# DLRM tower on one core: nine tables looked up on TensorE instead of six, their bf16 parts by truncation, and a new order of the tile work

## The chip, the cores and the metric

One core of one Trainium2 chip runs the whole kernel as one launch. The metric is the device time in microseconds (us); lower is better. Engines are TensorE (PE; its weight loads are PEld), VectorE (DVE), ScalarE (ACT), GpSimd (POOL) and SyncE (SP).

## The reference

For a batch of 512 samples there are 26 embedding tables of 128 columns (nine of 1000 rows, the others of 1250, 12500 and 125000) and a dense vector of 128 numbers.

```python
e = stack([tbl_n[ids[:, n]] for n in range(26)], axis=1)      # 512 x 26 x 128
combined = concat([dense[:, None, :], e], axis=1)             # 512 x 27 x 128
interactions = einsum('bfd,bgd->bfg', combined, combined)     # 27 x 27 per sample
z = concat([dense, interactions[:, iu, ju]], axis=1)          # the 351 pairs above the diagonal
h = relu(concat([z, dense]) @ W_top1 + b_top1)                # 607 -> 512
h = relu(h @ W_top2 + b_top2)                                 # 512 -> 256
y = h @ W_top3                                                # 256 -> 1
```

All of it is fp32.

## The kernel before

The batch is cut into four tiles of 128 samples. Each sample needs a 27 x 27 gram matrix of its 27 vectors, and the tower needs the 351 pairs of it. `cols` holds, for each tile and each sample, the 27 vectors as columns (embedding dimension on the partitions, 32 slots per sample).

**Two ways fill `cols`.** The first `RESIDENT` tables of 1000 rows (six before) are looked up on PE. A table is loaded whole (8 chunks of 125 rows); VectorE makes a one-hot matrix of 125 x 512 for each chunk (`one_hot`, L494), and PE multiplies table chunk by one-hot (`look_up`, L251). To keep fp32 the table is split into three bf16 parts whose sum is the value: ScalarE rounds (`high` L409, `middle` L417), VectorE subtracts (`residue` L503, `low` L509). So one lookup is 3 parts x 8 chunks = 24 matmuls of 512 columns, accumulated in one PSUM bank; ScalarE copies the result into `cols` (`copy_found`, L423). Every other table is gathered: GpSimd issues one indirect DMA per table and tile, each of 128 rows (L229, 4 tiles x 20 tables = 80), in order of the tiles; PE transposes the gathered rows in groups of four (`transposes`, L242), and ScalarE or VectorE copies each group into `cols` (`copy_group`, L377), the two by turns, since there are two PSUM banks for the groups.

**Then each tile s passes stages 0 to 6** (`stage`, L328): 256 matmuls of 28 columns (`gram_of`, L270), a transpose on VectorE that puts each sample's gram on one partition (L488) and a copy of its needed half (L492), three PE transposes of the pairs (`turn_pairs`, L280), a copy by ScalarE (L401), layer 1 (its dense part L298, its pairs part L303), layer 2 (L316) and layer 3 (L325), with relus between. Layers 2 and 3 of tile s-1 stand beside the gram of tile s. Transposes of tile s+1 are put between stages by `beside_stage`. The dense part of layer 1 reads its moving operand out of `cols` with a step of 32 elements.

The order of each engine is written out by hand; engines meet through semaphores. SP's queue issues the tables and, after the first lookup, the weights. PE runs eight matmuls on the identity (L354) before the first lookup. Nothing runs on GpSimd but a few constants and the gathers, whose only wait is for the ids.

## Time and profile before

| what | value |
|---|---|
| median of 3 runs | 128.76 us (128.23 to 130.53) |
| profiled execution, device time | 129.04 us |
| profiled execution, span of the core | 127.2 us |
| mean granted clock of TensorE in it | 0.893 |
| PE busy | 100.1 us (79%) |
| PE weight loads busy | 73.2 us (57%) |
| DVE busy | 56.8 us (45%) |
| ACT busy | 40.4 us (32%) |
| POOL busy | 79.5 us (62%) |
| bytes moved | 12.24 MB |

The span runs from the first to the last instruction of the core; the device time is 1.84 us longer in the profiled execution. PE's busy time is modelled from pipelined matmuls, so a busy PE is not a PE at its peak. The mean duration of an instruction is its latency; where instructions of one kind follow each other closely, the pitch (time of a run of them by their count) is what they cost.

### The profile page before, as it was taken

The page shows a single profiled execution, that of the slowest core. Times are in us where ns is not written, and L with a number is a line of the kernel's source. Part 1 is how long each engine was busy: PE and PEld are TensorE (multiplying, and loading weights), DVE is VectorE, ACT ScalarE, POOL GpSimd, SP SyncE. Part 2 cuts the span into 40 slices and gives each one's busy share as a digit, 9 for nine tenths or more (in the row PEclk, how much of TensorE's full clock was granted, in tenths as well). Part 3 has the DMA queues.
Part 4 walks back from the last instruction along what each step waited for, and adds up shares of the span by engine and source line. Part 5 has one row for each costly group of instructions (what it writes and reads, how often), then busy time and mean ns, then how long its engine had stood idle before and what let it go on. Part 6 is the DMA issues. An engine that isn't in the chain of part 4 may idle for free.

```text
span 127.2 us, 3381 instructions
## 1 busy us (share of the span) xinstructions
PE 100.1 (79%) x1488; PEld 73.2 (57%) x1488; DVE 56.8 (45%) x112; ACT 40.4 (32%) x64; POOL 79.5 (62%) x87
## 2 busy tenths in 40 slices
PE   5679999999999966799949574197998272949893
PEld 5523545454555555699737363197877162949691
DVE  3098769999999330604009231030533031007112
ACT  4156399877345140043200413010303200400121
POOL 3878878887778877777787877777787872000000
PEclk9999999999999999559999999755699955589999
DMA  2999999789932112122121212122221211000000
GB/s 61 245 269 281 262 246 230 216 252 270 224 103 62 44 46 66 50 59 61 48 61 48 62 44 62 45 63 54 54 61 46 63 41 41 0 5 5 0 0 1
DMA packets 6148, 12.24 MB, mean 96 GB/s; under 512 B 2075, under 2 KB 2075, under 8 KB 6134
## 3 DMA queue, kind: packets, MB, share of 16 engines
q1 hardware_dynamic: 3574, 6.79, 20.1%
q0 software_dynamic: 2560, 5.25, 16.0%
q8 instruction: 11, 0.18, 0.6%
q14 instruction: 3, 0.02, 0.1%
HBM read 12.03 MB, written 0.00 MB: 95 GB/s over the span
## 4 chain that ended last, share of the span: by engine, by line
POOL 60%; issue 21%; PE 12%; DMA 3%; POOLq 1%; ACT 0%; DVE 0%
POOL rows L229 60%; PE layer_ps L316 4%; PE layer_ps L292 4%; PE gram L277 3%; DMA rows<-table,ids_sb 2%; DMA ids_sb<-ids 1%; PE layer_ps L325 1%; POOLq L75 1%; PE turned L248 1%; PE layer_ps L286 0%; ACT pairs L401 0%; DVE y L482 0%
## 5 line engine op out<-in xcount | busy, mean ns | idle before, releaser
L229 POOL DMA_INDIRECT rows<-table,ids_sb x80 | 78.7, 984 | 25.4 <-issue 24.1
L261 PE MATMUL gram<-onehot,parts 125*128 125x512 bf16 x144 | 35.0, 403 | 1.8 <-DVE onehot L500 1.8
L261 PEld LDWEIGHTS gram<-onehot,parts 125*128 125x128 bf16 x144 | 14.7, 103 | 20.0 <-issue 3.0
L248 PE MATMUL turned<-identity,rows 128*128 128x128 f32 x80 | 14.4, 315 | 11.1 <-DMA rows<-table,ids_sb 11.1
L382 DVE COPY cols<-turned 128x512 f32<-128x512 f32 x10 | 10.6, 1061 | 22.0 <-PE turned L248 22.0
L382 ACT COPY cols<-turned 128x512 f32<-128x512 f32 x10 | 10.7, 1068 | 30.6 <-PE turned L248 30.6
L277 PE MATMUL gram<-cols 128*32 128x28 f32 x1024 | 14.3, 211 | 6.7 <-issue 6.4
L488 DVE STREAM_TRANSPOSE grams<-gram 128x896 f32<-128x896 f32 x4 | 7.3, 1836 | 26.9 <-PE gram L277 26.9
L248 PEld LDWEIGHTS turned<-identity,rows 128*128 128x128 f32 x80 | 10.7, 160 | 13.4 <-DMA rows<-table,ids_sb 11.9
L277 PEld LDWEIGHTS gram<-cols 128*32 128x32 f32 x1024 | 12.7, 127 | 8.8 <-issue 8.2
L500 DVE TENSOR_SCALAR onehot<-ids,row_number 125x512 bf16<-125x512 f16 x48 | 14.9, 378 | 4.0 <-ACT ids L407 4.0
L292 PE MATMUL layer_ps<-pairs,w1p 126*128 126x128 f32 x96 | 14.5, 307 | 2.2 <-ACT pairs L401 2.2
L292 PEld LDWEIGHTS layer_ps<-pairs,w1p 126*128 126x128 f32 x96 | 13.4, 220 | 3.1 <-ACT pairs L401 2.9
L316 PE MATMUL layer_ps<-h,w2s 128*128 128x128 f32 x64 | 11.2, 325 | 0.3 <-issue 0.2
L316 PEld LDWEIGHTS layer_ps<-h,w2s 128*128 128x128 f32 x64 | 10.1, 236 | 0.8 <-issue 0.4
L512 DVE TENSOR_TENSOR parts<-table,parts 125x512 bf16<-125x512 f32 x12 | 7.9, 692 | 2.0 <-ACT parts L421 1.9
L426 ACT COPY cols<-gram 128x512 f32<-128x512 f32 x6 | 6.4, 1061 | 7.1 <-PE gram L261 7.1
L401 ACT COPY pairs<-layer_ps 126x384 f32<-126x384 f32 x4 | 2.0, 488 | 20.4 <-PE layer_ps L286 20.4
L421 ACT CAST parts<-table 125x512 bf16<-125x512 f32 x12 | 7.1, 619 | 3.8 <-DVE table L507 3.7
L507 DVE TENSOR_TENSOR table<-table,parts 125x512 f32<-125x512 f32 x12 | 7.8, 686 | 0.3 <-ACT parts L415 0.3
L292 PE MATMUL layer_ps<-cols,w1ds 128*128 128x128 f32 x32 | 7.7, 395 | 0.0
L415 ACT CAST parts<-table 125x512 bf16<-125x512 f32 x12 | 7.0, 618 | 2.0 <-DMA table<-table 2.0
(30 smaller groups left out, 43.8 us busy)
## 6 DMA issues: line engine op xcount, KB each, us to landing
table<-table SPq DMA_DIRECT2D x12, 224.0 KB
ids_wide<-small_ids SPq DMA_DIRECT2D x6, 256.0 KB, 5.7
rows<-table,ids_sb POOLq DMA_INDIRECT x80, 3.1
w1p<-w_pairs SPq DMA_DIRECT2D x1, 756.0 KB
w1d<-w_dense SPq DMA_DIRECT2D x1, 512.0 KB, 5.0
w2s<-w SPq DMA_DIRECT2D x1, 512.0 KB, 10.5
table<-table SPq DMA_DIRECT2D x12, 26.0 KB
dense_sb<-dense SPq DMA_DIRECT2D x1, 256.0 KB, 6.2
```

Of the source, the lines that this page charges most:

```text
L229: pool.indirect_dma_start(rows[:, t, n, :], None, tables[n], bass.IndirectOffsetOnAxis(ap=ids_sb[:, t, f - 1:f].bitcast(U32), axis=0)).the ...
L248: last = pe.transpose(turned[:, b, n, :], rows[:, t, f - RESIDENT - 1, :], identity[:])
L261: last = pe.matmul(found_ps[j % 2], parts[:, j % TABLES, part, c, :], onehot[:, j % 2, c, :], start=(part == 0 and c == 0), stop=(part == ...
L277: last = pe.matmul(gram_rows[Q * k:Q * (k + 1), q, 0:G], one, one[:, 0:G], start=True, stop=True)
L292: return pe.matmul(h1_ps[n], weights[:, n * P:(n + 1) * P], rhs, start=start and n % 2 == 0, stop=stop, skip_group_check=True)
L316: last = pe.matmul(h2_ps[m], w2s[:, n, m * P:(m + 1) * P], h1[:, n, :], start=(n == 0), stop=(n == C1 - 1))
L382: copy(cols[:, t, :, f0:f0 + n].rearrange("d b f -> d f b"), turned[:, b, 0:n, :]).then_inc(group_copied[b], 1)
L421: act.copy(parts[:, j % TABLES, 1, cs], table[:, j % TABLES, cs]).then_inc(middle_ready, 1)
L488: dve.transpose(by_sample, by_column).then_inc(gram_turned, 1)
L500: dve.tensor_scalar(onehot[:, j % 2, c, :], ids16[0:VP, j % 2, :], row_number[:, c:c + 1], None, ALU.is_equal).then_inc(onehot_ready, 1)
L507: dve.tensor_tensor(half, half, parts[:, j % TABLES, 0, HALVES[h]], ALU.subtract).then_inc(residue_ready, 1)
L512: dve.tensor_tensor(parts[:, j % TABLES, 2, HALVES[h]], table[:, j % TABLES, HALVES[h]], parts[:, j % TABLES, 1, HALVES[h]], ALU.subtract) ...
```

## The change

- `RESIDENT` goes from 6 to 9: nine tables are looked up, 17 are gathered (68 gathers, five groups per tile, the last with one table).
- The parts are cut off, not rounded. Part 0 is the upper 16 bits of each fp32 word, read in place as bf16 with a step of two; VectorE subtracts it from the table into `rest`, part 1 is the upper half of `rest`, and VectorE subtracts it into `low`, part 2. ScalarE's `high` and `middle` are gone, and each subtraction is one instruction of 1024 elements (two of 512 for the first table).
- The last three tables (6, 7, 8) are looked up in halves: 24 matmuls of 256 columns for tiles 0 and 1, and 24 for tiles 2 and 3. Three of the six halves are placed among the pieces of the work that follows; two stand between and behind the pieces of tile 0's gram.
- Every gram is made in two pieces of 128 matmuls with other work between them; the group transposes of tile s+1 and s+2 stand earlier. ScalarE alone copies the groups that are transposed beside the lookups, and makes all relus of tiles 0 to 2; VectorE's relus stay in the last tile alone.
- Layer 1's dense part reads a new contiguous copy, `dense_t`.
- The last tile's VectorE transpose is done in two pieces and its pairs in three chunks, each with its own halving, PE transpose and ScalarE copy; eight matmuls on the identity (`keep_warm`) are put on PE where it waits there.
- Before the first lookup PE runs 31 narrow and 9 wide matmuls on the identity (before: 8 wide). The first row of ids is loaded by ScalarE's DMA queue. The order in which samples of a tile are stored changes (`Q * k + q`).
- Table buffers go from 3 to 4, one-hot buffers from 2 to 3. The weights no longer wait for the first lookup, but stand behind the last table in SP's queue.

```diff
-RESIDENT = 6
+RESIDENT = 9
+LATE = 3
-WARM = 8
+WARM = 9
+WARM_NARROW = 31
+KEEP = 6
+KEEP_MORE = 2
-TABLES = 3
+TABLES = 4
+HOTS = 3
...
+        last_pairs_ps = [turned[0:PAIRS, 0, 0, :], turned[0:PAIRS, 1, 0, :], pairs_ps[:, 2 * P:3 * P]]
...
+            beside = {2: [(0, 0)], 3: [(0, 1)], 4: [(0, 2)], 5: [(0, 3)], 6: [(0, 4), (1, 0)], 7: [(1, 1)], 8: [(1, 2)]}
...
-                    sp.wait_ge(low_ready, 2 * (j - TABLES + 1))
+                    sp.wait_ge(found, j - TABLES + 1)
...
+            def part_of(j, part, c):
+                b = j % TABLES
+                upper = slice(2 * c * D + 1, 2 * (c + 1) * D, 2)
+                return (table_halves[:, b, upper], rest_halves[:, b, upper], low[:, b, c * D:(c + 1) * D])[part]
...
+            def look_up_half(j, h):
+                if h == 0 and j < RESIDENT - 1:
+                    pe.wait_ge(found_copied, j - 1)
+                for part in range(PARTS):
+                    for c in range(VC):
+                        if h == 0:
+                            wait_for_part(j, part, c)
+                        last = pe.matmul(found_half_ps[h][j - FULL], part_of(j, part, c),
+                                         onehot[:, j % HOTS, c, h * HALF:(h + 1) * HALF],
+                                         start=(part == 0 and c == 0), stop=(part == PARTS - 1 and c == VC - 1))
+                last.then_inc(found, 1)
...
+            def turn_last_pairs(c):
+                pe.wait_ge(gram_halved, TILES + c)
+                pe.transpose(last_pairs_ps[c], halves[:, c * FIRST:(c + 1) * FIRST, :].rearrange("b a s -> b (a s)"),
+                             identity[:]).then_inc(pairs_turned, 1)
...
-                    layer1(n, w1ds, cols[:, t, :, RESIDENT].rearrange("d (q k) -> d k q", k=QUADS), start=True)
+                    if t > 0 and n % 2 == 0:
+                        pe.wait_ge(h1_relued[n // 2], t)
+                    layer1(n, w1ds, dense_t[:, t, :], start=True)
...
+            for _ in range(WARM_NARROW):
+                pe.matmul(turned[0:Q, 1, 0, 0:G], identity[:, 0:Q], identity[:, 0:G], start=True, stop=True)
+            keep_warm(WARM)
             for j in range(RESIDENT):
                 if j == 1:
                     transpose_dense()
-                for k in beside_lookup(j):
-                    transposes(0, k)
-                look_up(j)
+                for t, k in beside_lookup(j):
+                    transposes(t, k)
+                if j < FULL:
+                    look_up(j)
+                else:
+                    look_up_half(j, 0)
+                if j == FULL + 1:
+                    look_up_half(FULL, 1)
+            early, late = range(0, Q // 2), range(Q // 2, Q)
+            transposes(1, 3)
+            transposes(1, 4)
+            pe.wait_ge(found_copied, found_count(RESIDENT - 1, 0))
+            wait_for_tile(0)
+            gram_part(0, early)
+            look_up_half(FULL + 1, 1)
+            gram_part(0, late)
+            look_up_half(FULL + 2, 1)
+            transposes(2, 0)
+            layer1_dense(0)
...
+            transposes(3, 3)
+            layer2(2, [0], range(C1))
+            transposes(3, 4)
+            layer2(2, [1], range(C1))
+            wait_for_tile(LAST)
+            gram_part(LAST, early)
+            layer3(2)
+            layer1_dense(LAST)
+            gram_part(LAST, late)
+            keep_warm(KEEP)
+            turn_last_pairs(0)
+            keep_warm(KEEP_MORE)
+            layer1_last_pairs(0, range(C1 // 2))
+            turn_last_pairs(1)
+            layer1_last_pairs(0, range(C1 // 2, C1))
+            turn_last_pairs(2)
+            for n in range(C1):
+                layer1_last_pairs(1, [n])
+                layer1_last_pairs(2, [n])
...
+            def subtract_upper(j):
+                b = j % TABLES
+                dve.wait_ge(table_landed[j], 32)
+                if j >= TABLES:
+                    dve.wait_ge(found, j - TABLES + 1)
+                for first in first_chunks(j):
+                    words, upper = of_chunks(j, first)
+                    dve.tensor_tensor(rest[0:VP, b, words], table_words[:, b, words], table_halves[:, b, upper],
+                                      ALU.subtract).then_inc(rest_ready, 1)
+                for first in first_chunks(j):
+                    words, upper = of_chunks(j, first)
+                    dve.wait_ge(rest_ready, split_count(j, first))
+                    dve.tensor_tensor(low[:, b, words], rest[0:VP, b, words], rest_halves[:, b, upper],
+                                      ALU.subtract).then_inc(low_ready, 1)
```

## Rows read from the trace of the kernel before

**Rows 1.** Chain that ended last, by time: start us, us, what (whole span).

```profile
88.52 0.94 POOL rows L229
...
104.75 2.52 DMA rows<-table,ids_sb
...
107.31 1.11 PE turned L248 x4
```

**Rows 2.** Page, costliest groups: line, engine, count | busy us, mean ns | idle.

```profile
L500 DVE TENSOR_SCALAR onehot<-ids,row_number 125x512 bf16<-125x512 f16 x48 | 14.9, 378 | 4.0 <-ACT ids L407 4.0
...
L512 DVE TENSOR_TENSOR parts<-table,parts 125x512 bf16<-125x512 f32 x12 | 7.9, 692 | 2.0 <-ACT parts L421 1.9
...
L507 DVE TENSOR_TENSOR table<-table,parts 125x512 f32<-125x512 f32 x12 | 7.8, 686 | 0.3 <-ACT parts L415 0.3
```

**Rows 3.** Timeline, PE, whole span: start us, us, line, names, count [idle before].

```profile
1.52 3.79 PE L354 MATMUL turned<-identity 128*128 128x128 f32 x16 [1.52 <-POOL identity L221]
7.12 8.28 PE L261 MATMUL gram<-onehot,parts 125*128 125x512 bf16 x24 [1.81 <-DVE onehot L500]
...
21.29 5.34 PE L261 MATMUL gram<-onehot,parts 125*128 125x512 bf16 x24
26.48 0.60 PE L248 MATMUL turned<-identity,rows 128*128 128x128 f32 x4
26.91 5.34 PE L261 MATMUL gram<-onehot,parts 125*128 125x512 bf16 x24
...
45.11 2.01 PE L277 MATMUL gram<-cols 128*32 128x28 f32 x149 [0.30 <-issue]
48.97 1.35 PE L277 MATMUL gram<-cols 128*32 128x28 f32 x107 [1.84 <-issue]
...
54.67 3.55 PE L292 MATMUL layer_ps<-pairs,w1p 126*128 126x128 f32 x18
```

**Rows 4.** Timeline, every engine, after the last gather: columns as in rows 3.

```profile
114.31 0.80 PE L277 MATMUL gram<-cols 128*32 128x28 f32 x70 [1.73 <-issue]
...
115.14 1.84 DVE L488 STREAM_TRANSPOSE grams<-gram 128x896 f32<-128x896 f32 x1 [9.70 <-PE gram L277]
...
116.03 1.91 PE L292 MATMUL layer_ps<-cols,w1ds 128*128 128x128 f32 x8
117.02 0.55 DVE L492 COPY halves<-grams 128x378 f32<-128x378 f32 x1
...
117.86 0.60 PE L325 MATMUL layer_ps<-h,vec 128*1 128x128 f32 x4
...
119.50 2.94 PE L292 MATMUL layer_ps<-pairs,w1p 126*128 126x128 f32 x24 [0.57 <-ACT pairs L401]
...
122.29 2.16 PE L316 MATMUL layer_ps<-h,w2s 128*128 128x128 f32 x16
```

**Rows 5.** Timeline, DVE and PE weight loads, first lookup.

```profile
6.22 1.17 DVE L500 TENSOR_SCALAR onehot<-ids,row_number 125x512 bf16<-125x512 f16 x4 [3.98 <-ACT ids L407]
...
12.63 0.15 PEld L261 LDWEIGHTS gram<-onehot,parts 125*128 125x128 bf16 x1 [0.28 <-issue]
...
13.06 1.84 PEld L261 LDWEIGHTS gram<-onehot,parts 125*128 125x128 bf16 x9 [0.28 <-issue]
```

**Rows 6.** Timeline, POOL and DVE, lookup stage.

```profile
24.34 1.78 POOL L229 DMA_INDIRECT rows<-table,ids_sb  x1 [0.30 <-issue]
...
30.17 2.56 DVE L500 TENSOR_SCALAR onehot<-ids,row_number 125x512 bf16<-125x512 f16 x8
30.17 0.94 POOL L229 DMA_INDIRECT rows<-table,ids_sb  x1 [0.30 <-issue]
```

**Rows 7.** Windows, POOL: stretch, busy (x count), PEclk, DMA share, GB/s.

```profile
2.89:43.59 40.70, 31.56 (x30) 1.00 0.80 211
43.59:104.75 61.16, 46.22 (x50) 0.84 0.21 55
```

**Rows 8.** Page, granted TensorE clock in 40 slices of the span, in tenths.

```profile
PEclk9999999999999999559999999755699955589999
```

More of the change, by code:

```diff
@@ L129, in dlrm_tower @@
         dense_landed = sem("dense_landed")
[L130 removed]
+        table_landed = [sem(f"table_landed{j}") for j in range(RESIDENT)]
         row_index_ready = sem("row_index_ready")
@@ L272, in gram_of, with wait_for_tile, gram_part @@
+            def wait_for_tile(t):
                 if t > 0:
                     pe.wait_ge(gram_turned, t)
-                for q in range(Q):
+                for b in range(BANKS):
+                    pe.wait_ge(group_copied[b], uses(t, NG, b))
+            def gram_part(t, qs):
+                for q in qs:
                     for k in range(QUADS):
-                        one = cols[:, t, QUADS * q + k, :]
+                        one = cols[:, t, Q * k + q, :]
                         last = pe.matmul(gram_rows[Q * k:Q * (k + 1), q, 0:G], one, one[:, 0:G], start=True, stop=True)
-                last.then_inc(gram_done, 1)
+                if qs.stop == Q:
+                    last.then_inc(gram_done, 1)
@@ L357, in _ @@
                     transpose_dense()
-                for k in beside_lookup(j):
-                    transposes(0, k)
-                look_up(j)
-            for k in BEFORE_STAGES:
-                transposes(1, k)
-            for s in range(TILES):
-                for k in range(7):
-                    stage(s, k)
-                    for g in beside_stage(s, k):
-                        transposes(s + 1, g)
+                for t, k in beside_lookup(j):
+                    transposes(t, k)
@@ new lines, in _ @@
+            look_up_half(FULL + 2, 1)
+            transposes(2, 0)
+            layer1_dense(0)
+            wait_for_tile(1)
+            gram_part(1, early)
+            pe.wait_ge(found_copied, RESIDENT + LATE)
+            turn_pairs(0)
+            transposes(2, 1)
+            layer1_pairs(0)
+            transposes(2, 2)
+            gram_part(1, late)
+            transposes(2, 3)
+            layer2(0, range(C2), range(C1))
+            transposes(2, 4)
+            layer1_dense(1)
+            pe.wait_ge(cols_zeroed, 1)
@@ new lines, in _ @@
+            wait_for_tile(2)
+            gram_part(2, early)
+            turn_pairs(1)
+            layer3(0)
+            transposes(3, 0)
+            layer1_pairs(1)
+            transposes(3, 1)
+            gram_part(2, late)
+            layer2(1, range(C2), range(C1))
+            layer1_dense(2)
+            turn_pairs(2)
+            layer3(1)
+            transposes(3, 2)
+            layer1_pairs(2)
+            transposes(3, 3)
+            layer2(2, [0], range(C1))
+            transposes(3, 4)
@@ new lines, in _ @@
+            layer2(2, [1], range(C1))
[11 more added lines that the diff above has]
+            turn_last_pairs(2)
+            for n in range(C1):
+                layer1_last_pairs(1, [n])
+                layer1_last_pairs(2, [n])
@@ L465, in _ @@
-            relu_h2(LAST)
+                if j < FULL:
+                    copy_found(j)
+                else:
+                    copy_found_half(j, 0)
+                if j == FULL + 1:
+                    copy_found_half(FULL, 1)
+            both = range(2)
+            copy_groups([(1, 3), (1, 4)])
+            copy_found_half(FULL + 1, 1)
+            copy_found_half(FULL + 2, 1)
+            copy_pairs(0)
+            copy_groups([(2, 0), (2, 1)])
+            relu_h1(0, both)
+            copy_groups([(2, 2), (2, 3)])
@@ new lines, in _ @@
+            relu_h2(0, both)
+            copy_groups([(2, 4)])
+            copy_pairs(1)
+            copy_groups([(3, 0)])
+            relu_h1(1, both)
+            copy_groups([(3, 1)])
+            relu_h2(1, both)
+            copy_pairs(2)
+            copy_groups([(3, 2)])
+            relu_h1(2, both)
+            copy_groups([(3, 3)])
+            relu_h2(2, [0])
+            copy_groups([(3, 4)])
+            relu_h2(2, [1])
+            for c in range(CHUNKS):
+                act.wait_ge(pairs_turned, TILES + c)
+                act.copy(pairs[:, LAST % 2, c, :], last_pairs_ps[c]).then_inc(pairs_copied, 1)
@@ L467, in _, with copy_groups, relu_h1_upper @@
+            relu_h1(LAST, [0])
+            relu_h2(LAST, [0])
         @block.vector
         def _(dve):
-            def relu_h1(t):
+            def copy_groups(groups):
+                for t, k in groups:
+                    if bank(t, k) == 1:
+                        copy_group(dve, dve.tensor_copy, t, k)
+            def relu_h1_upper(t):
                 dve.wait_ge(vec_landed, 16)
@@ L492, in turn_gram, with turn_last_gram, halve_last_gram @@
                 dve.tensor_copy(halves[:], grams[:, 0:F, 1:1 + SHIFTS]).then_inc(gram_halved, 1)
-            def one_hot(j, cs):
+            def turn_last_gram(g0, g1):
+                dve.wait_ge(gram_done, TILES)
+                dve.transpose(by_sample[:, g0:g1], by_column[:, g0:g1]).then_inc(gram_turned, 1)
+            def halve_last_gram(c):
+                dve.wait_ge(gram_turned, TILES + (c > 0))
+                dve.wait_ge(pairs_turned, LAST)
+                part = slice(c * FIRST, (c + 1) * FIRST)
+                dve.tensor_copy(halves[:, part], grams[:, part, 1:1 + SHIFTS]).then_inc(gram_halved, 1)
```

271 lines of the change are left out of this document (113 added, 158 removed).

## The prediction

> **What bounds the kernel now.** I read the chain of waits first, then TensorE's timeline, then the windows of the gathers. The chain is GpSimd's gathers from the first to the last: the 80 of them start between 2.89 and 104.75, 1.357 us apart (40.70 / 30) while tables are loaded and looked up, and 1.248 apart (61.16 / 49) after that [rows 7]. The last one's data frees PE at 107.31, 2.56 after its start [rows 1]. Behind that stands a tail of 20 us on PE: transposes, layer 2, the last gram to 115.11, then layers to the end of the span at 127.2 [rows 4]. So the end is 107.3 + 19.9, and the span is carried by gathers up to the last tile. PE's clock falls to about half in slices 26 to 28 and 32 to 34, the latter with the wait for the last gathers, and in slices 16 and 17 too, right after tile 0's gram [rows 8].
>
> PE is the next in line. A lookup costs 5.62 with its four transposes, of which the transposes are 0.43 (26.91 - 26.48), so 5.19 for 24 matmuls of 512 columns, 0.216 each [rows 3]. The change moves work from the engine that bounds to the one that nearly does; the question is what PE's queue adds up to.
>
> **The gathers' new end.** Twelve fewer are issued. The 68th gather of before starts at 88.52 [rows 1]. The lookup stage lasts about ten microseconds longer, so some eight more gathers run at 1.357 and not at 1.248: 0.9 later, 89.4. Its data is there at 89.4 + 2.56 = 92.0.
>
> **PE's first lookup.** Before, it runs from 7.12 to 15.40 [rows 3]. Its weight loads come 0.43 apart at 12.63 and from 13.06 on 0.20 apart (1.84 / 9) [rows 5]: 512 columns in 0.43 is the lower of TensorE's two levels (1.2 GHz), in 0.216 the upper (2.4), though the clock row shows 9 throughout there [rows 8]. PE had been busy without a gap from 7.12 to the rise, 5.9 us. The warm-up starts PE at 1.52 [rows 3] and with the new one no gap is left. No row shows a narrow matmul on one column group; 13 ns (a gram matmul, 1.35 / 107, four column groups at once) is one bound, 0.216 the other [rows 3]. I take four times the gram's pitch, doubled for the lower level: 0.1, so 31 are 3.3 us. The nine wide ones, at 0.24 per record (3.79 / 16 for eight of them) of which each makes two, are 4.3, so the warm-up ends near 9.1, and if the clock rises as it did before, 5.9 us into unbroken work, it has risen by then. The lookup is then 24 x 0.216 = 5.2: end at 14.3. Its vector work does not hold it: eight one-hots from 6.22 at 0.31 each (14.9 / 48), four subtractions of 0.65 (7.8 / 12) [rows 2, 5], done at 11.3, and four matmuls behind that end at 12.2. Bounds: 12.2, and 16.2 if the clock rises at 13.06 as before. I take 14.3, nearest to the rate of the later lookups.
>
> **VectorE and ScalarE in the lookups.** VectorE pays eight one-hots (2.5) and two subtractions of 1024 elements, which I cost as two of 512 each (2.6): 5.1 per table. That is what it pays now, without waits for ScalarE's roundings between, and less than PE's 5.6. Three one-hot buffers and four tables let it run ahead. So it hides behind PE, and so do the removed roundings; their removal is worth nothing by itself.
>
> **PE from 14.3 to the end of the last gram**, item by item, all at the upper level:
> - five whole lookups at 5.19 [rows 3]: 25.9.
> - six halves of 24 matmuls of 256 columns. No row shows this size. The lower bound is half of 0.216, the upper all of it (no gain from fewer columns). The nearest row is four transposes of 128 columns, each with its own full weight load, in 0.43 [rows 3], so a weight load fits into 0.108; I take that, 2.6 a half: 15.6. The upper bound would be 31.1. The stepped read of the upper halves is in this: those fp32 transposes load words four bytes apart as well.
> - 72 transposes at 0.108: 7.7.
> - four grams at 3.4 (2.01 + 1.35, without the stall) [rows 3]: 13.6.
> - layer 1 dense four times. Its stepped read costs 1.91 for 8 records, while the pairs' 24 records with contiguous operands take 2.94 [rows 4], 0.122 each; so 0.98 each: 3.9.
> - pairs three times 2.94: 8.8; layer 2 three times 2.0 (16 records at 0.122, 2.16 with its wait): 6.0; layer 3 three times 0.6: 1.8 [rows 4]; turning of pairs, three transposes each, 0.5 with a small gap: 1.5.
> - the gram's stalls: see below, 2.0.
> - hand-offs: PE waits a little for a PSUM copy before pairs of tile 0, for the last half's copy before gram 0, and for relus before layer 2 of tile 2: 1.2, between 0 and 3.
>
> That is 88.0, so the last gram ends at 102.3. PE comes to the last group's transposes about 6.6 earlier (half of layer 2, 1.0; gram, 3.4; layer 3, 0.6; dense, 1.0; stall, 0.5; the transpose itself), at 95.7. The gathers' data is there at 92.0, so it is hidden by 3.7 us: GpSimd has left the path.
>
> **The stalls.** Within a gram PE stops once for issue, with nothing to wait for: 1.84 in tile 0's, after 149 matmuls, and 1.73 in the last [rows 3, 4]; the two between have one too. Pieces of 128 matmuls with lookups or layer 1 between leave more time per instruction, but a piece can still fall on it, most of all in the last gram, where only 1.6 us stand between. Bounds 0 and 7.2 (four as before); I take 0.5 a gram. The Trainium skill (Runtime: NRT & Kernel Launch, Instruction fetch mechanics) says that instructions come in blocks of 256 and that fetching them is hidden behind issue. By that no stall would stand in these rows, so the trace disagrees on the hiding; with it the sum would be 2.0 less.
>
> **The tail after the last gram.** Before, 12.1 us from 115.11 to 127.2, with pairs starting 4.4 behind the gram, since layer 2, dense and layer 3 stand between [rows 4]. Now those are ahead. The new path: VectorE turns 23 of 28 columns (1.84 x 23/28 = 1.5), halves a third (0.55 / 3 and a fixed part, 0.25), PE transposes, ScalarE copies (together 0.7 with the semaphores): pairs start 2.6 behind the gram. The other chunks follow beneath; 24 records, two more transposes and a wait for the last copy take 3.6, so pairs end 6.2 behind it instead of 7.3. The rest is unchanged. The tail is 11.0. The eight keep-warm matmuls fit into PE's wait.
>
> **Sum.** 102.3 + 11.0 = 113.3 span; the profiled execution lay 1.84 above its span (129.04 against 127.2), so 115.1, said as **115.5** because a sum of pitches leaves out small gaps. The profiled execution was 0.3 above the median of 128.76, which is within that. A change within 2% (126.2 to 131.3) is about what a measurement of this kernel can't tell from none.
>
> **Rivals.**
> - *The clock falls in the new order.* It fell once with no gather to blame [rows 8], and 18 pair records then cost 3.55 instead of 2.2 [rows 3]: some 2.3 us for a fall of two slices. Against it: the fall in slices 32 to 34 comes with a wait for gathers, which goes. For it: grams in pieces leave PE thinly used for longer. Two falls give 120. Chance 0.13.
> - *The pieces stall as the whole grams did*, so that this part doesn't do what it should: 7.2 instead of 2.0, 120.7. Chance 0.07.
> - *Halves cost more than half.* At the price of a whole lookup's matmul the sum is 131; midway 123. Against it: the transposes' pitch. Chance 0.05.
> - *VectorE holds the gathers up, and they bound again; slower.* The place is the lookup stage, with 72 one-hots instead of 48. The longest gather lasts 1.78 against 0.94 [rows 6]. If each of the first 38 lost those 0.84, the last would start at 2.89 + 38 x 2.1 + 29 x 1.248 = 119, with 2.6 + 6.6 + 11.0 + 1.8 behind it: 141. It costs nothing until 3.7 us are lost, and makes the kernel slower by 2% once 20 are, 0.5 per gather. Against it: a gather that ran beneath eight one-hots took 0.94 [rows 6], and the mean loss of the stage is 0.11 [rows 7]. Chance 0.03. The Trainium skill (SBUF — State Buffer, SBUF: two separate sides) says that a vector instruction in a two-port mode locks GpSimd out while it writes descriptors; the one-hot gather at 0.94 disagrees as far as one-hots go.
> - *The forecast*, within 112 to 119: 0.72.
>
> The range takes in no stalls and an early first lookup below (112), two clock falls or whole stalls above (121). Faster by over 2%: 0.93, within 2%: 0.04, slower: 0.03.
>
> **What would show it.** The chain of waits should be PE through lookups and grams, GpSimd only ahead. No wait of PE for a gathered group in the last tile above 0.3; lookup loads at 0.2 from the first on, the first lookup ended near 14.3; halves in 2.6; issue waits in grams below 1 each; dense at 1.0; pairs 2.6 behind the last gram's end. The prediction is wrong if PE waits on one-hots or tables, if the clock row shows 5 for more than two slices, or if the last group's data comes after 96.

## The result and the profile after

The changed kernel takes 112.19 us as the median of four runs (110.38 to 112.49) against 129.23 for the kernel before beside it; the ratio is 0.862, 95% interval 0.844 to 0.881. Two more sets of its runs, each beside the kernel before, gave 0.871 (0.863 to 0.880) and 0.868 (0.862 to 0.873). The ratio of 0.862 is not that of the two medians: it leaves out executions over 1.5% above the fastest of the same kernel (111.15 over 128.90). The profiled execution took 112.49 us, the longest of the four, with a span of 110.7. The ratio times 128.76 is 111.0, where the forecast was 115.5 with a range from 112 up. The direction was right, the gain was sized 4.5 us too small, and the new bound was right for some executions alone.

TensorE in the changed kernel, timeline: start us, us, line, names, count [idle before].

```profile
1.52 3.51 PE L403 MATMUL turned<-identity 128*32 128x28 f32 x62 [1.52 <-POOL identity L241]
4.96 2.64 PE L399 MATMUL turned<-identity 128*128 128x128 f32 x18
8.02 1.90 PE L293 MATMUL gram<-onehot,table 125*128 125x512 bf16 x8 [0.42 <-DVE onehot L641]
...
41.41 0.71 PE L268 MATMUL turned<-identity,rows 128*128 128x128 f32 x5
...
45.70 0.66 PE L268 MATMUL turned<-identity,rows 128*128 128x128 f32 x4 [0.96 <-DMA rows<-table,ids_sb]
...
55.34 2.05 PE L323 MATMUL gram<-cols 128*32 128x28 f32 x128
...
60.05 1.83 PE L323 MATMUL gram<-cols 128*32 128x28 f32 x128
...
64.88 1.06 PE L354 MATMUL layer_ps<-dense_t,w1ds 128*128 128x128 f32 x8
...
94.62 1.30 PE L323 MATMUL gram<-cols 128*32 128x28 f32 x128
...
97.39 0.77 PE L323 MATMUL gram<-cols 128*32 128x28 f32 x66
98.94 0.73 PE L323 MATMUL gram<-cols 128*32 128x28 f32 x62 [0.78 <-issue]
```

The waits of TensorE in it, summed by releaser: us in total, times, longest us.

```profile
PE turned L268 <- DMA rows<-table,ids_sb: 1.0, 1, 1.0
PE gram L323 <- issue: 0.8, 1, 0.8
```

The page's clock row and its row of the instruction queue: packets, MB, share.

```profile
PEclk9999999999999999999999999999999999999999
...
q8 instruction: 13, 0.21, 0.8%
```

Read against [rows 3, 4, 8]: the warm-up runs without a gap, 62 records of the narrow matmuls in 3.51 and 18 of the wide ones in 2.64. The first lookup starts at 8.02 and has the upper level's pitch from its first matmul. The five items of transposes at 41.41 stand behind the sixth whole lookup. Halves follow one another 2.62 apart. The dense part takes 1.06 where it took 1.91. The gram's pieces of 128 take 1.3 to 2.05 each. Of tile 0's stall of 1.84 nothing is left, and in the last tile there is 0.78 where there was 1.73. The clock row is 9 in all forty slices: no fall. PE waits for a gathered group once, at 45.70 (idle 0.96).

The tail, every engine:

```profile
99.72 1.54 DVE L626 STREAM_TRANSPOSE grams<-gram 128x736 f32<-128x736 f32 x1 [2.93 <-PE gram L323]
101.29 0.28 DVE L633 COPY halves<-grams 128x126 f32<-128x126 f32 x1
...
101.63 0.33 PE L341 MATMUL turned<-identity,halves 128*126 128x128 f32 x1 [0.42 <-DVE halves L633]
...
102.00 0.27 ACT L583 COPY pairs<-turned 126x128 f32<-126x128 f32 x1 [6.90 <-PE turned L341]
...
102.31 0.71 PE L354 MATMUL layer_ps<-pairs,w1p 126*128 126x128 f32 x4
...
103.53 2.34 PE L354 MATMUL layer_ps<-pairs,w1p 126*128 126x128 f32 x16
...
105.85 2.02 PE L384 MATMUL layer_ps<-h,w2s 128*128 128x128 f32 x16
```

The last gram ends at 99.7, the first pair records start at 102.31, 2.6 behind it, and the pair records end at 105.9, 6.2 behind. From the gram's end to the end of the span there are 11.0 us, where it was 12.1 [rows 4].

The start of the gathers, every engine, and then all gathers together (duration ns min/median/max, first and last start us; time to landing):

```profile
0.74 0.40 ACTq L543 DMA_DIRECT2D ids_wide<-small_ids  x1
...
0.74 0.38 SPq L214 DMA_DIRECT2D ids_sb<-ids  x1
...
5.91 1.10 POOL L249 DMA_INDIRECT rows<-table,ids_sb  x1 [4.36 <-DMA ids_sb<-ids]
```

```profile
L249 POOL DMA_INDIRECT rows<-table,ids_sb x68: 940/944/1469, 5.9 to 90.7; - x68
...
DMA to landing us min/median/max: 2.4/7.4/9.3
```

Here is something that the prediction did not have. Two transfers are now issued at the same moment, ScalarE's row of ids and SyncE's table of ids; the second, which the gathers wait for, lands after 4.9 us instead of 1.9. The first gather starts at 5.91, not at 2.89 [rows 7], and the data of a gather lands 7.4 us after issue in the median, where it was 3.1 in the kernel before (4.9 in the last repeat of the changed kernel, so this varies).

### The profile page after: what moved, and what is told of

Its sections match the earlier page's. It is cut to its first block, busy times and chain, and to the rows that moved or that the text cites. A ratio compares the mean times of both kernels' runs of the same rounds, so it can differ in the third digit from the quotient of the medians.

```text
span 110.7 us, 3867 instructions
## 1 busy us (share of the span) xinstructions
PE 103.5 (93%) x1700; PEld 78.8 (71%) x1700; DVE 65.2 (59%) x122; ACT 38.1 (34%) x65; POOL 66.1 (60%) x75
## 4 chain that ended last, share of the span: by engine, by line
PE 52%; POOL 21%; DMA 13%; issue 9%; DVE 2%; ACT 1%
POOL rows L249 21%; PE layer_ps L354 13%; PE gram L323 11%; PE layer_ps L306 10%; DMA rows<-table,ids_sb 8%; PE layer_ps L384 7%; DMA ids_sb<-ids 4%; PE turned L268 4%; PE gram L306 2%; PE layer_ps L393 2%; DVE grams L626 1%; PE layer_ps L334 1%; ACT cols L540 1%; ACT pairs L524 0%; PE turned L399 0%
## 5 line engine op out<-in xcount | busy, mean ns | idle before, releaser
L249 POOL DMA_INDIRECT rows<-table,ids_sb x68 | 65.3, 960 | 24.8 <-issue 20.4
L641 DVE TENSOR_SCALAR onehot<-ids,row_number 125x512 bf16<-125x512 f16 x72 | 23.3, 393 | 4.6 <-ACT ids L530 4.6
L490 DVE COPY cols<-turned 128x512 f32<-128x512 f32 (+1 forms) x6 | 5.8, 960 | 15.1 <-PE turned L268 15.1
L323 PE MATMUL gram<-cols 128*32 128x28 f32 x1024 | 13.1, 196 | 1.5 <-issue 0.8
L490 ACT COPY cols<-turned 128x512 f32<-128x512 f32 (+1 forms) x14 | 13.0, 942 | 4.4 <-PE turned L268 4.4
L354 PE MATMUL layer_ps<-pairs,w1p 126*128 126x128 f32 x96 | 12.1, 279 | 0.3 <-ACT pairs L524 0.2
L293 PE MATMUL gram<-onehot,table 125*128 125x512 bf16 x48 | 11.4, 379 | 0.4 <-DVE onehot L641 0.4
L653 DVE TENSOR_TENSOR rest<-table 125x1024 f32<-125x1024 f32 (+1 forms) x10 | 11.4, 1150 | 0.0
L293 PE MATMUL gram<-onehot,rest 125*128 125x512 bf16 x48 | 11.4, 379 | 0.0
L293 PE MATMUL gram<-onehot,low 125*128 125x512 bf16 x48 | 11.3, 379 | 0.0
L658 DVE TENSOR_TENSOR low<-rest 125x1024 bf16<-125x1024 f32 (+1 forms) x10 | 11.1, 1116 | 0.3
L530 ACT CAST ids<-ids_wide 128x512 f16<-128x512 int32 x9 | 5.7, 628 | 12.4 <-DMA ids_wide<-small_ids 12.4
```

Of the source, the lines that this page charges most:

```text
L249: pool.indirect_dma_start(rows[:, t, n, :], None, tables[n], bass.IndirectOffsetOnAxis(ap=ids_sb[:, t, f - 1:f].bitcast(U32), axis=0)).the ...
L293: last = pe.matmul(found_ps[j % 2], part_of(j, part, c), onehot[:, j % HOTS, c, :], start=(part == 0 and c == 0), stop=(part == PARTS - 1 ...
L323: last = pe.matmul(gram_rows[Q * k:Q * (k + 1), q, 0:G], one, one[:, 0:G], start=True, stop=True)
L354: return pe.matmul(h1_ps[n], weights[:, n * P:(n + 1) * P], rhs, start=start and n % 2 == 0, stop=stop, skip_group_check=True)
L490: copy(cols[:, t, :, f0:f0 + n].rearrange("d b f -> d f b"), turned[:, b, 0:n, :]).then_inc(group_copied[b], 1)
L641: dve.tensor_scalar(onehot[:, j % HOTS, c, :], ids16[0:VP, j % 2, :], row_number[:, c:c + 1], None, ALU.is_equal).then_inc(onehot_ready, 1)
```

## The experiments

All are edits of the changed kernel unless the text says otherwise.

**The changed kernel again.**

> The changed kernel once more, unaltered. Both theories expect the ratio to stay at 0.86 and the last gram to end near 99.6. It gives the spread on this chip: runs so far lay between 110.4 and 112.5 us, which no term of the sum explains.

Measured: 111.77 us (111.29 to 112.81), ratio 0.871 (0.863 to 0.880), span 109.8. The last gram's stall was 0.5 and there was no wait for a gathered group. The first gather started at 5.1. So the wait of 1.0 in the first profile comes and goes, and runs of one kernel differ by 1 to 2 us.

**The gathers' ids first.**

```diff
-                if j > 0:
+                if True:
                     sp.dma_start(ids_wide[:, j % 2], ...)
...
-            act.dma_start(ids_wide[:, 0], ...).then_inc(wide_landed[0], 16)
```

> The changed kernel, but the first row of ids for the one-hots is issued by SyncE behind the gathers' ids, as in the kernel before, and not by ScalarE's queue beside them. Theory: in the changed kernel the gathers' ids landed 4.9 us after issue and not 1.9, because another transfer was issued at the same moment; so the first gather moves back from 5.9 to 2.9, every group's data comes 3 us earlier, the 1.0 us wait of PE for a group at 45 us goes, and the kernel gains 1.0 to 1.6 us. Rival: the late landing is chance, or the wait at 45 us comes from transfers that take 9 us to land whatever their start, and nothing is gained (within 0.3).

```profile
L249 POOL DMA_INDIRECT rows<-table,ids_sb x68: 940/944/1482, 2.8 to 87.8; - x68
```

Measured: 111.37 us (111.0 to 112.09), ratio 0.868 (0.861 to 0.875). The first gather is back at 2.8 and the last starts at 87.8 instead of 90.7. That part of the theory held, its price did not: against the changed kernel timed beside it the gain is 0.4 us, less than the expected 1.0, and within the spread of either. The gathers' delay eats slack and costs only when a group comes late. Over all experiments with nine tables in the new order, ten profiles have ScalarE's transfer beside that of the ids, and in five of them PE waits for groups, 0.6 to 1.1 us in all; in none of the five profiles with the ids first does it.

**Whole grams.**

```diff
             gram_part(0, early)
-            look_up_half(FULL + 1, 1)
             gram_part(0, late)
+            look_up_half(FULL + 1, 1)
```

and likewise for the other tiles (in the last one both pieces stand where the second stood).

> The changed kernel, but both pieces of each gram directly one behind the other (where the first stood; in the last tile where the second stood). Theory: cutting the grams is what took the issue stalls away, so each whole gram stalls by 1.7 to 1.9 us again and the kernel loses 5 to 6.5 us. Rival: the stalls depend on where the instruction stream stands and not on the pieces; then the loss is under 2 us.

```profile
PE gram L323 <- issue: 5.5, 4, 2.1
```

Measured: 117.87 us (117.01 to 118.8), ratio 0.917 (0.905 to 0.928): 6.1 us slower than the changed kernel timed beside it, of which 5.0 are issue stalls (5.5 against 0.5). In three of four runs the mean clock was 0.985 as well. Of the parts tested one by one, the cutting of the grams is the largest.

**The stepped dense read.**

```diff
-                    layer1(n, w1ds, dense_t[:, t, :], start=True)
+                    layer1(n, w1ds, cols[:, t, :, RESIDENT], start=True)
```

> The changed kernel, but layer 1's dense part reads its moving operand out of the gram's columns again, 32 elements apart. Theory: a record then costs 0.24 and not 0.12 us, all four uses lie on PE's path, so the loss is 3.5 to 3.8 us. Rival: the dense parts stand where PE would wait anyway (the relus, the gram's turn), and the loss is under 1.5.

```profile
63.89 1.91 PE L354 MATMUL layer_ps<-cols,w1ds 128*128 128x128 f32 x8
```

Measured: 114.54 us (114.21 to 115.18), ratio 0.890 (0.884 to 0.897): 2.8 us slower. The record's price is as expected (1.91 for eight), four times 0.85 is 3.4; but the profile shows no issue stall at all, 0.5 less, so some of the longer read was paid back by instructions that came in the meantime.

**The old warm-up.**

```diff
-WARM = 9
-WARM_NARROW = 31
+WARM = 8
+WARM_NARROW = 0
```

> The changed kernel, but ahead of the first lookup PE runs the eight wide matmuls of the kernel before alone and no narrow ones. Theory: the long warm-up is what puts the first lookup at 0.216 us per matmul; without it the clock rises some 5 to 6 us into the lookup as before, lookup 0 ends near 15 to 16 and not at 13.3, and the kernel loses 1.7 to 2.7 us. Rival: the vector work would have held the first lookup anyway, and the loss is under 0.7.

```profile
7.56 1.90 PE L293 MATMUL gram<-onehot,table 125*128 125x512 bf16 x8 [2.25 <-DMA table<-table]
```

```profile
PE gram L323 <- issue: 1.8, 1, 1.8
PE turned L399 <- issue: 1.8, 1, 1.8
...
PE layer_ps L354 <- issue: 0.4, 1, 0.4
```

Measured: 116.28 us (113.63 to 117.45), ratio 0.907 (0.896 to 0.918). The median is 4.5 us above the changed kernel's 111.8, more than the theory's 1.7 to 2.7; the profiled execution, 113.63, lies within. The reason does not fit even there: the first lookup ran at the upper level from 7.56 on and ended earlier than in the changed kernel. The loss was elsewhere: 4.0 us of issue stalls at 61.2, 80.8 and 101.7, in tile 0's gram, in pairs, and among the keep-warm matmuls. The profiled execution had a mean clock of 1.00; the other three, at 115.6 to 117.5 us, had 0.970 to 0.985, so clock falls that no trace shows are in the median too. That raised the question of where in the instruction stream a piece stands.

**No keep-warm matmuls in the last tile.**

```diff
-KEEP = 6
-KEEP_MORE = 2
+KEEP = 0
+KEEP_MORE = 0
```

> The changed kernel without the eight matmuls on the identity in the last tile. Theory, by the prediction: they only fill PE's wait of about 2 us for the vector transpose, so nothing changes (within 0.4 us). Rival: with that wait empty the granted clock falls, the 41 records of layers 1 and 2 and 3 behind it cost up to 0.2 and not 0.12, and the kernel loses 2 to 4 us.

```profile
PEclk9999999999999999999999999999999999985599
```

```profile
100.65 0.47 PE L341 MATMUL turned<-identity,halves 128*126 128x128 f32 x1 [1.93 <-DVE halves L633]
...
103.77 3.70 PE L354 MATMUL layer_ps<-pairs,w1p 126*128 126x128 f32 x16
```

Measured: 113.29 us (110.81 to 114.27). The runs are of two kinds: at a mean clock of 1.00 they took 110.8 and 112.5, at 0.97 they took 114.1 and 114.3. In the profiled one PE idled 1.93 us for the vector transpose, the clock row shows 5 in two slices, and the sixteen pair records took 3.70 instead of 2.34. So the rival holds in half of the runs, at some 2 to 3 us. The prediction's "they fit into PE's wait" was true and missed what they are worth.

**The tail in one.**

```diff
-            turn_last_pairs(0)
...
+            turn_pairs(LAST)
+            keep_warm(KEEP_MORE)
+            layer1_pairs(LAST)
```

> The changed kernel, but the last tile's pairs in one: one vector transpose of 28 columns, one halving, three PE transposes together, one copy, 24 layer records. Theory: the three chunks start layer 1 some 0.9 us earlier and cost 0.3 in interleaving; pairs then end 7.0 to 7.3 behind the last gram's end and not 6.2, so the loss is 0.8 to 1.3 us. Rival: the wait for the last chunk's copy eats the gain, and nothing changes (within 0.4).

```profile
99.00 0.73 PE L323 MATMUL gram<-cols 128*32 128x28 f32 x62 [0.73 <-issue]
...
103.44 2.92 PE L354 MATMUL layer_ps<-pairs,w1p 126*128 126x128 f32 x24 [0.21 <-ACT pairs L518]
```

Measured: 112.4 us (111.33 to 113.25), ratio 0.874 (0.866 to 0.882). The last gram ends at 99.7 and pairs end at 106.3, 6.6 behind it instead of 6.2. In the profile the three chunks are worth 0.4 us, half of what was expected, and in the runs nothing that can be told from the spread. Ahead of the tail this profile has PE waiting 1.1 us for a gathered group at 92 us.

**The kernel before with nine tables, nothing else.**

```diff
-RESIDENT = 6
+RESIDENT = 9
```

> The kernel before with nine looked-up tables and nothing else changed (its own order, rounded parts, whole grams, stepped dense read). Theory: the gathers leave the path here too, but PE's queue in the old order sums to about 60.4 at the end of the lookups, 58 for four tiles (stalls 1.8 each, dense 1.9, waits for the gram's turn) and 5 behind, so the span is 123 to 125.5 and the gain 1 to 3%: most of the change's 14% is the new order. Rival: moving the three tables is most of it, span under 119.

```profile
PE gram L277 <- issue: 8.8, 6, 2.2
```

```profile
PEclk9999999999999999999999998699995999965799
```

Measured: 130.21 us (129.63 to 131.59), ratio 1.019 (1.008 to 1.030), span 127.7. This is the run that says most about the change. The twelve gathers are gone, PE never waits for a gathered group, and still the kernel is no faster than before: its interval lies 0.8 to 3.0% above. My figure of 123 to 125.5 was too low: PE has 8.8 us of issue stalls and not 7.2, and the clock still falls, behind the grams of tiles 1, 2 and 3, though no gather is late. So moving the tables alone gains nothing; it takes the rest of the change to use the room that it gives. The opposite case, the rest of the change with six tables, was not run; eight tables, below, is the nearest.

**The same, with the parts cut off.** In addition to the nine tables:

```diff
-            def high(j): ...
-            def middle(j): ...
...
+                dve.tensor_tensor(rest[0:VP, j % TABLES, words], table_words[:, j % TABLES, words],
+                                  table_halves[:, j % TABLES, upper], ALU.subtract).then_inc(residue_ready, 1)
```

> The kernel before with nine looked-up tables and the parts cut off instead of rounded (four table buffers), still in its own order of the tile work. Theory, by the prediction: the roundings were hidden behind PE, so against the kernel before with nine tables alone, which took 1.02 of the kernel before, this changes at most the first lookup's wait (1.9 us for a rounded part) and ends at 1.00 to 1.02. Rival: the roundings on ScalarE held up the lookups or the copies, and this ends under 0.98.

Measured: 128.29 us (126.6 to 130.91), ratio 0.994 (0.991 to 0.998). Against nine tables alone that is 1.9 us by the medians and 2.5% by the ratios; it ends a little below what was expected (1.00 to 1.02). PE's waits for rounded parts in the first two lookups (1.9 and 0.8) are gone in its profile, with 1.5 for one-hots in their place. By the spread of clocks (0.933 to 0.973 over its runs) I can't divide the rest. The truncation is worth 2 to 3 us in this order of the work; how much of that lies at the start is not shown.

**Eight tables.** `RESIDENT = 8`, 72 gathers, one group's transposes moved behind the lookups, and two of the halved lookups' PSUM banks exchanged.

> The changed kernel with eight looked-up tables and 72 gathers, all else equal. Theory: PE's queue gets 5.2 us shorter, but the last gather starts 5 us later (near 95) and its data comes near 97.6, 2.6 us behind the point at which PE now reaches the last group (92.7); so PE waits there 7 to 8 us, its clock may fall in the wait, and the kernel loses 2.5 to 4 us. Rival: PE's shortening counts more than the gathers' delay, and it gains 1 us or more.

```profile
PE gram L323 <- issue: 4.7, 2, 2.6
PE turned L268 <- DMA rows<-table,ids_sb: 4.3, 4, 1.8
```

```profile
PEclk9999999999999999996799999998599999869999
```

Measured: one run of 116.05 us and three of 119.4 to 119.5, so 4 to 8 us slower. The sign is as the theory has it, the size is above its 2.5 to 4. PE's waits for gathers are only 4.3, where 7 to 8 were expected, but the clock falls in three places and a gram stalls for issue by up to 2.6 (4.7 in all). With less work on PE the kernel got slower: PE has gaps, and the stream, 48 records shorter, lies differently.

**Grams in quarters.** Four pieces of 64 instead of two of 128, with the ids first. Tile 0's quarters stand between parts of the halved lookups, those of the last tile between halves of the dense part. For tile 1:

```diff
-            gram_part(1, early)
+            gram_part(1, parts4[0])
             pe.wait_ge(found_copied, RESIDENT + LATE)
             turn_pairs(0)
+            gram_part(1, parts4[1])
             transposes(2, 1)
-            layer1_pairs(0)
+            layer1_pairs(0, lower)
+            gram_part(1, parts4[2])
+            layer1_pairs(0, upper2)
```

> The changed kernel with the ids' transfer put back on SyncE and each gram in four pieces of 64 matmuls between lookups, transposes and layer parts. Theory: a piece of 128 takes 1.8 us where gathers run beside, but 1.3 in the last tile, and the lost half microsecond is instruction supply as the whole stalls are; pieces of 64 give supply time to catch up, 64 matmuls then take 0.65 to 0.75 and the kernel gains 1.5 to 3 us over the pieces of 128. Rival: the slower pieces are what a gram matmul costs beside other engines, and cutting finer gains nothing (within 0.5) or costs by the switches.

Measured: 110.67 us (110.03 to 111.18), ratio 0.862 (0.859 to 0.865). Against the ids first alone (0.868, measured at another time) that is 0.7 us, not 1.5 to 3: a quarter takes 0.76 to 1.0, and 0.65 to 0.75 was expected.

**The instruction stream moved by +92 and by -96.** Only the warm-up changes, at about equal time on PE:

```diff
-WARM = 9
-WARM_NARROW = 31
+WARM = 0
+WARM_NARROW = 63
```

and for -96 `WARM = 16`, `WARM_NARROW = 0`.

> The changed kernel with 63 narrow and no wide warm-up matmuls instead of 31 and 9: about the same time on PE, 92 more instructions ahead of everything (each matmul of either kind is two matmul and two load records). Theory: issue stalls fall where a boundary of the instruction stream lies in thin work, so moving the stream by 92 changes their sum from the 0.5 to 0.8 us of the changed kernel to something else, 1 to 4 us, at other places, and the time follows it; lookup 0 ends at 13 to 14 as before. Rival: the stalls hang on the pieces alone, their sum stays under 1 us at the same places, and the time stays at 111 to 112.

```profile
PE gram L323 <- issue: 1.2, 3, 0.5
```

> The changed kernel with 16 wide and no narrow warm-up matmuls: PE is busy from 1.5 to about 7.5 too, but with 96 fewer instructions. This is the disputed run: with eight wide ones alone the profiled lookup 0 ended early (12.6) and the kernel was still slower by 2 us, with 4.0 us of issue stalls. Theory of the stream: stalls of 2 to 4 us here as well (in tile 0's gram and in the keep-warm matmuls), time 112.5 to 115. Rival, by the clock: a full warm-up without a gap was all that the eight lacked, and the time goes back to 111 to 112.

```profile
7.97 1.89 PE L293 MATMUL gram<-onehot,table 125*128 125x512 bf16 x8
```

```profile
PE gram L323 <- issue: 3.5, 2, 1.8
```

Measured: +92: 111.64 us (110.73 to 113.24), ratio 0.866 (0.862 to 0.870), three stalls, 1.2 in all. -96: 116.27 us (115.51 to 117.38), ratio 0.904 (0.898 to 0.911), two stalls of 1.64 and 1.82, and a clock row with a fall behind the second; its four runs have mean clocks of 0.970 to 0.985. Both had the first lookup at full pitch, starting at 8.51 and 7.97. So the old warm-up's loss is not the first lookup's clock: a full warm-up without the narrow matmuls loses the same 4.5 us, of which some 2.8 are stalls and the rest goes with the clock. It is not smooth: +92 was within 0.2 us of the changed kernel, which the theory had not said.

**Instruction blocks beside the stalls.** The traces show what the stalls are. They hold the packets of the instruction queue, q8, each of 16 KB. In the 19 profiles there are 39 stalls of 0.2 us or more on PE before an instruction that waits for no semaphore. Every one of them stands 193 or 194 above a multiple of 256 in the count of PE's records (matmuls, weight loads and its sequencer's), and every one ends 1.24 to 1.55 us after a packet of q8 has landed. In the whole grams, for example, three stalls end at 57.99, 81.38 and 102.68, and packets landed at 56.64, 80.01 and 101.24. PE stops because the next block of 256 is not there yet. How long it stops goes with how fast it used up the block before (from the start of the block's first record to that of its last):

| kernel | gram matmuls in the block before | that block took, us | stall behind it, us |
|---|---|---|---|
| before with nine tables | 128 | 1.08 | 2.18 |
| stream moved by -96 | 127 | 1.29 | 1.82 |
| stream moved by -96 | 126 | 1.93 | 1.64 |
| changed kernel | 116 | 2.67 | 0.78 |
| changed kernel, repeat | 115 | 2.68 | 0.50 |
| stream moved by +92 | 115 | 2.67 | 0.51 |
| ids first | 116 | 2.66 | 0.22 |
| stepped dense read | 115 | 3.50 | none |

A gram matmul makes two records, so a piece of 128 is exactly one block. Moved by -96, the block boundaries fall nearly on the ends of two pieces, and these blocks hold almost nothing else; moved by +92, the fullest hold 119 gram matmuls, and heavier work fills the rest. That is why one shift costs and the other does not. One block of 128 in the -96 kernel was followed by no stall: the next block's packet had landed at 54.05, 1.8 us before it was needed. The last row is also why the stepped read cost less than its records.

**The same two shifts with quarters.**

> The kernel with grams in quarters and the ids' transfer on SyncE, its instruction stream moved by +92 (63 narrow, no wide). Theory: pieces of 64 between other work are less exposed to a boundary, so the sum of stalls stays under 1.5 us and the time within 1 us of 110.7. Rival: quarters are as exposed, and it moves by as much as the halves do.

> The same kernel in quarters, its stream moved by -96 (16 wide, no narrow). Theory and rival as for +92: under 1.5 us of stalls and within 1 us of 110.7, or as much as the halves.

```profile
PE gram L324 <- issue: 3.4, 3, 1.2
```

Measured: +92: 111.75 us (110.39 to 113.96), ratio 0.871 (0.868 to 0.874), one stall of 0.6; the time is at the edge of what the theory allows. -96: 114.35 us (113.94 to 114.65), ratio 0.890 (0.888 to 0.893), three stalls of 1.0 to 1.2. The -96 shift costs 3.7 us over quarters unshifted, where it cost the halves 4.5: a little less exposed, and by no means the 1 us that was expected. Here the rival is nearer. The blocks say why: the three ahead of its stalls hold 122, 122 and 119 gram matmuls, since little stands between the quarters.

**Halves and quarters on one chip.**

> The changed kernel once more, beside the kernel in quarters on one chip. Both theories expect a ratio of 0.86 to 0.875, stalls of 0.5 to 0.8 us at the last gram.

> The kernel with grams in quarters and the ids' transfer on SyncE, unaltered from its first run, beside the changed kernel. Theory: its gain of about 1 us (0.862 against 0.871 in another call) is real, ratio under 0.866 and below the changed kernel's by 0.006 or more. Rival: the difference is the spread between calls, and the two stand within 0.004.

PE's waits for gathered groups in the changed kernel's profile here, and the chain that ended last, share by engine:

```profile
PE turned L268 <- DMA rows<-table,ids_sb: 0.6, 2, 0.4
```

```profile
POOL 57%; issue 19%; PE 12%; DMA 7%; DVE 2%; POOLq 1%; ACT 0%
```

The first two quarters of tile 0's gram in the quarters kernel:

```profile
54.32 0.86 PE L324 MATMUL gram<-cols 128*32 128x28 f32 x64
...
56.09 0.81 PE L324 MATMUL gram<-cols 128*32 128x28 f32 x64
```

Measured: changed kernel 111.95 us, ratio 0.868 (0.862 to 0.873); quarters 110.38 us (109.97 to 110.5), ratio 0.858 (0.854 to 0.862). The quarters with the ids first are faster by 1.1%: the intervals just meet, but the slowest of their runs is faster than the fastest of the changed kernel (110.79). How much of that is the ids and how much the quarters was not timed side by side. There was no issue stall in this profile. This is the fastest version found, and it spreads over 0.5 us where the changed kernel spreads over 2. In this execution of the changed kernel the chain runs through GpSimd's gathers up to the group that PE starts on at 91.85, after a wait of 0.36.

## Why the prediction missed by its steps

The forecast was 4.5 us above 111.0. Of these, 2.6 stand in the profile's span (113.3 forecast, 110.7 measured), 0.4 were added by rounding up, and 1.5 are by how much the profiled execution lay above 111.0. Three steps failed: the stalls were sized at 2.0 and measured 0.78, the first lookup was to end at 14.3 and ended at 13.3, and GpSimd had not left the path with 3.7 us to spare. The last one did not make the forecast too high; it hid a cost.

- *The bound moves from GpSimd to PE*: half right. GpSimd's gathers are 21% of the chain in the changed kernel's first profile, ahead of 45.7 us, none of it in the first repeat (PE 92%), and 57% in the second, up to 91.85 us. The slack of 3.7 was not there. The gathers started 3.0 late, a step that I had read only as a load moved to another queue; the last began at 90.7 and by the 2.56 of [rows 1] its data came at 93.3, and PE reached the last group at 93.5. With the ids first, the slack is 2.4. That the stage's gathers would stay 1.357 apart was wrong too: the first thirty were 1.27 apart and all of them (90.7 - 5.9) / 67 = 1.266, which gave back 1.7.
- *First lookup, 14.3*: 13.3, over by 1.0. The narrow matmuls were sized right (0.113 each, taken as 0.1). The wide ones took 2.64 and not 4.3, since the pitch fell from 0.21 to 0.11 per record at the fourth of the eighteen (at the tenth in the first repeat). My 14.3 also rested on one execution: with the same eight matmuls the first lookup ended at 15.4 in [rows 3] and at 14.0 with nine tables.
- *Lookups 5.19, halves 2.6, transposes 0.108, dense 0.98, tail 11.0*: measured 5.19, 2.62, 0.11, 0.99 and 11.0. The size that no row showed, a matmul of 256 columns, fell on the nearest row's bound.
- *Stalls, 2.0*: 0.78 in this profile, 0.5 and 0.5 in the two repeats. Over by 1.2 to 1.5. This is the term that was mis-sized in kind as well: I put half a microsecond on each gram, but a stall depends on what one block of 256 records holds, with 0.5 or 3.5 us at the same pieces. The upper bound of 7.2 was misread too. It takes four stalls of 1.8; tile 2's was 0.7, and the kernel before has 6.4 in all:

```profile
PE gram L277 <- issue: 6.4, 5, 1.8
```

- *Hand-offs, 1.2*: 0.2 for a pairs copy; with the unforeseen wait of 1.0 for a group it comes to what I had, which is luck. In the repeat, 0.4.
- *The other terms* nearly cancel. From start to start, pairs came to 8.1 and not 8.8, grams without the stall to 13.1 and not 13.6, layers 2 and 3 and the turning of pairs to 8.5 and not 9.3; the transposes to 8.8 and not 7.7, the halves to 16.0 and not 15.6.
- *Rounding up from 115.1 to 115.5*: had no row behind it, and went the wrong way.

The last gram ends at 99.7 against 102.3, and these 2.6 divide into the first lookup's 1.0, the stalls' 1.2 and 0.4 of the other terms; the tail is as forecast.

*The rivals.* The clock fell in no profile of the changed kernel. In the last tile the keep-warm matmuls have a part in that, as half of the runs without them show; the prediction had costed them at nothing and named no use for them. That pieces stall nearly as whole grams is real where the blocks lie otherwise (3.5 us with the stream moved by -96). Costlier halves and held-up gathers did not come: with 72 one-hots the median gather took 0.944 and the longest 1.47, shorter than the longest before (1.78) [rows 6]. The Trainium skill (SBUF — State Buffer, SBUF: two separate sides) has a two-port vector operation lock GpSimd out; no row here shows such a loss from one-hots.

On the stalls, the Trainium skill (Runtime: NRT & Kernel Launch, Instruction fetch mechanics) says that instructions come in blocks of 256, 16 KiB each. The instruction queue's row agrees (13 packets, 0.21 MB: 16 KB each), and so do the 39 stalls, all at the same place in a block of 256 records. It also says that this is hidden; whole grams with 5.5 us of stalls say no.

*What stays open.* Of the 18 us between nine tables alone (130.2) and the changed kernel, the runs price the cut grams (6.1), the contiguous dense read (2.8) and the truncated parts (2 to 3, in the old order). The halved lookups, the earlier transposes and the new placement of layers 2 and 3 were not tested alone, nor was the new order with six tables. Why the clock fell behind the stalls in some executions and not in others no run shows. The 1 to 2 us between runs of the changed kernel go in part with the waits for tables and groups; the rest was not traced.

## What to carry to other kernels

When a shift of work makes another engine the bound, it may gain nothing by itself: nine tables in the old order were no faster, and much of the 14% came with feeding PE so that it did not run dry of instructions. Break up runs of very small matmuls with heavy ones, so that no block of 256 records is made of small ones alone, and when a small edit ahead of them changes the time by several microseconds, look at the issue stalls before you believe in the edit. Count a load that is moved to another queue against what it now runs beside.

## What the runs showed of the hardware

- TensorE's stalls for issue, 39 of 0.2 us or more in 19 profiles, all stand 193 or 194 above a multiple of 256 in the count of its records and end 1.24 to 1.55 us after a 16 KB packet of the instruction queue has landed. A block of 256 records used up in 1.08 us was followed by a stall of 2.18, one in 2.67 by 0.78, one in 3.50 by none.
- The same pieces of small matmuls stalled for 0.5 to 0.8 us in all with the warm-up unchanged (111.8 us), 1.2 with 92 instructions more ahead (111.6 us) and 3.5 with 96 fewer (116.3 us).
- A gram matmul of 28 columns, four column groups by turns, cost 10 ns (1.30 us for 128) in the last tile and 13 to 16 ns in the others, where gathers and copies ran beside.
- An idle of 1.93 us in the last tile was followed by the lower clock level in its profile, and half of that kernel's runs show it in their mean clock; with the wait filled by matmuls, none of the changed kernel's runs did.
- Two transfers issued at one moment on two queues: the 52 KB one landed after 4.9 us (4.1 and 4.8 in the repeats), and after 1.8 when it was issued alone ahead.
